# A two-stage retention and mixture-of-experts kernel: the DMA queue's order, the first step's order and its PSUM banks, and the place of one addition on VectorE

**Trace summary.** One profiled execution on the slowest core, in us unless ns is written; L12 is line 12 of the kernel. 1 busy time (PEld: TensorE's weight loads), 2 busy tenths in 40 slices (PEclk: granted clock), 3 DMA queues, 4 the chain that ended last, 5 costly groups with the idle time before them and its releaser, 6 DMA issues.

```text
span 326.4 us, 8935 instructions
## 1 busy us (share of the span) xinstructions
PE 289.1 (89%) x3662; PEld 225.1 (69%) x3662; DVE 222.1 (68%) x569; ACT 178.7 (55%) x257; POOL 205.2 (63%) x165
## 2 busy tenths in 40 slices
PE   8996848899999949999699977999799969995995
PEld 5662637678877838778487756877587758873784
DVE  2858517996689355992769808695679738983784
ACT  2445354556756337563583628746484547572872
POOL 3027385977966917769378655679588636570643
PEclk9999768999999977999899997999999997998999
DMA  7354230313110351004410061101520052005201
GB/s 240 103 159 133 65 134 2 132 59 122 50 37 4 100 193 54 14 2 141 154 65 2 20 210 67 66 2 43 188 66 2 4 173 89 33 4 186 104 0 64
DMA packets 13577, 26.80 MB, mean 82 GB/s; under 512 B 1120, under 2 KB 6624, under 8 KB 13536
## 3 DMA queue, kind: packets, MB, share of 16 engines
q1 hardware_dynamic: 13536, 26.23, 24.5%
HBM read 24.00 MB, written 2.23 MB: 80 GB/s over the span
## 4 chain that ended last, share of the span: by engine, by line
PE 48%; issue 18%; POOL 16%; DMA 6%; DVE 5%; ACT 3%; SPq 2%; POOLq 1%; DVEq 0%; ACTq 0%
POOL act_lo L1058 14%; PE h_ps L320 6%; PE y_ps L335 5%; PE y_ps L341 5%; PE h_ps L321 5%; PE h_ps L322 5%; PE y_ps L336 4%; DMA scale<-scratch 4%; DMA scratch<-combine_t 2%; PE bank L468 2%; DVE x_all L678 2%; PE bank L401 2%; PE bank L499 1%; PE bank L508 1%; PE bank L480 1%
## 5 line engine op out<-in xcount | busy, mean ns | idle before, releaser
L1058 POOL TENSOR_TENSOR act_lo<-act_f,act_hi 128x512 fp32r<-128x512 f32 x112 | 145.3, 1319 | 78.9 <-ACT act_f L944 78.6
L752 DVE SCALAR_TENSOR_TENSOR act_s<-h_ps,scale 128x1024 f32<-128x1024 f32 x64 | 77.9, 1218 | 62.3 <-DMA scale<-scratch 47.7
L939 ACT ACTIVATE act_hi<-act_s 128x1024 fp32r<-128x1024 f32 x64 | 67.8, 1060 | 69.4 <-DVE act_s L752 69.2
L944 ACT ACTIVATE act_f<-act_s 128x1024 f32<-128x1024 f32 x64 | 66.8, 1044 | 0.0
L320 PE MATMUL h_ps<-x_hi,w_lo 128*128 128x512 f32 x128 | 56.1, 438 | 6.0 <-DVE act_s L752 4.0
L335 PE MATMUL y_ps<-act_hi,w_lo 128*128 128x512 f32 x128 | 55.9, 436 | 0.0
L321 PE MATMUL h_ps<-x_lo,w_hi 128*128 128x512 f32 x128 | 52.2, 408 | 0.0
L336 PE MATMUL y_ps<-act_hi,w_hi 128*128 128x512 f32 x128 | 52.2, 407 | 0.0
L322 PE MATMUL h_ps<-x_hi,w_hi 128*128 128x512 f32 x128 | 52.1, 407 | 0.0
L341 PE MATMUL y_ps<-act_lo,w_hi 128*128 128x512 f32 x128 | 41.8, 409 | 0.1
L320 PEld LDWEIGHTS h_ps<-x_hi,w_lo 128*128 128x128 f32 x128 | 25.4, 198 | 12.8 <-DVE act_s L752 4.5
(11 more groups left out here) (125 smaller groups left out, 412.0 us busy)
## 6 DMA issues: line engine op xcount, KB each, us to landing
scale<-scratch SPq DMA_DIRECT2D x32, 512.0 KB, 3.8
x_t_in<-x_tr SPq DMA_DIRECT2D x8, 256.0 KB, 4.2
x_all<-x SPq DMA_DIRECT2D x8, 256.0 KB, 4.1
out<-out_sb SPq DMA_DIRECT2D x8, 256.0 KB, 2.0
scale<-w SPq DMA_DIRECT2D x1, 768.0 KB, 5.0
cst<-constants SPq DMA_DIRECT2D x1, 417.0 KB, 5.0
cst<-constants SPq DMA_DIRECT2D x1, 256.0 KB, 2.8
scale<-w SPq DMA_DIRECT2D x1, 256.0 KB, 5.9
```

The source lines that it names most:

```text
L752: nc.vector.scalar_tensor_tensor(out=act_s[:, u % 2], in0=h_ps[:, u % 2], scalar=0.0, in1=scale[:, f % 2, e].unsqueeze(1).to_broadcast([P, ...
L939: nc.scalar.activation(act_hi[:, u % 4], act_s[:, u % 2], ACT.Square).then_inc(act_hi_ready, 1)
L944: nc.scalar.activation(act_f[:, u % 2], act_s[:, u % 2], ACT.Square).then_inc(act_f_ready, 1)
L1058: nc.gpsimd.tensor_tensor(act_lo[:, u % 4, n], act_f[:, u % 2, n], act_hi[:, u % 4, n].bitcast(F32), ALU.subtract).then_inc(pool_low_ready, 1)
```

**Starting point.**

| | before |
|---|---|
| median of 3 runs | 327.1 us (326.84 to 328.75) |
| profiled execution, its own time | 328.22 us |
| its span, first to last instruction | 326.4 us |
| mean granted TensorE clock | 0.953 |
| TensorE matmul (PE) busy | 289.1 us (89%) |
| VectorE (DVE) busy | 222.1 us (68%) |
| ScalarE (ACT) busy | 178.7 us (55%) |
| GpSimd (POOL) busy | 205.2 us (63%) |
| chain that ended last, by engine | PE 48%, issue 18%, POOL 16%, DMA 6%, DVE 5% |

**Computes.**

```python
# x: (2, 2048, 128) fp32; 8 heads of 16; retention in chunks of 64; 8 experts, top 2, hidden 256
def step(S, c):                      # _retention, over the chunks of a sequence
    qc, kc, vc = c
    attn = jnp.einsum('bhid,bhjd->bhij', qc, kc) * D            # D: decay by distance, causal
    o_intra = jnp.einsum('bhij,bhje->bhie', attn, vc)
    o_inter = jnp.einsum('bhid,bhde->bhie', qc * decay_q, S)
    S_new = decay_s * S + jnp.einsum('bhjd,bhje->bhde', kc * decay_k, vc)
    return S_new, o_intra + o_inter

n = layernorm(x)
x = x + retention(n @ Wq, n @ Wk, n @ Wv) @ Wo
m = layernorm(x)
top_w, top_i = top_k(softmax(m @ Wg), 2); top_w = top_w / sum(top_w)
combine = sum(one_hot(top_i) * top_w)                           # (tokens, experts)
h = square(relu(einsum('td,edh->teh', m, W1)))
x = x + einsum('te,ted->td', combine, einsum('teh,ehd->ted', h, W2))
```

**Modification.** The queue now stores the roots of tile f+1 and issues the first two of its broadcast loads ahead of the store of the result of tile f-1. The last two broadcast loads stand at the head of the next round of the queue, ahead of the loads of tile f+4. The conditions of each transfer are as before. VectorE does the addition of the attention output for tile f+1 ahead of the first scaling of step f, rather than behind it. Ahead of the first step, the projections of tile 2 are no longer done: they move into the slots of step 0, as in the later steps, with their copies on ScalarE and VectorE. The centering of the W1 pieces takes turns between two PSUM banks, tile 0's routing and tile 1's chunk products get other banks, and the first expert product, with tile 1's chunk products, stands among the pieces. Ahead of low pieces 2 to 4, GpSimd waits for the roots.

```diff
         def chunk_bank(s, c):
-            return (h_bank[2], h_bank[3])[c] if s == 1 else (bank1[:], bank2[:])[c]
+            return (bank1[:], bank2[:])[c]
+        def route_bank(s):
+            return bank0[:] if s == 0 else bank1[:]
+        def piece_bank(i):
+            return bank0[:] if i in (2, 4) else y_ps[:]
 ...
-            def scales(s):
+            def store_roots(s):
                 sp.wait_ge(root_t_ready, s + 1)
 ...
                 sp.dma_start(scratch[s % 2].rearrange("(r p) -> r p", p=P), combine_t[:]).then_inc(root_stored, DMA)
                 sp.wait_ge(root_stored, DMA * (s + 1))
-                if s == 1:
+            def load_scale(s, j):
+                if j == 0 and s == 1:
                     sp.wait_ge(piece_low, PIECES)
                     sp.wait_ge(w2_low, 4)
-                for j in range(PARTS):
-                    if j == 0 and s >= 2:
-                        sp.wait_ge(act_s_ready, EXPERTS * (s - 1))
-                    if j == 1 and 1 <= s and s + 1 < TILES:
-                        sp.wait_ge(av_done, s + 2)
-                    if j >= 2:
-                        sp.wait_ge(act_s_ready, EXPERTS * s + 2 * j - 3)
+                elif j == 0 and s >= 2:
+                    sp.wait_ge(act_s_ready, EXPERTS * (s - 1))
+                elif j == 1 and 1 <= s and s + 1 < TILES:
+                    sp.wait_ge(av_done, s + 2)
+                elif j >= 2:
+                    sp.wait_ge(act_s_ready, EXPERTS * s + 2 * j - 3)
 ...
-            scales(0)
+            store_roots(0)
+            load_scale(0, 0)
+            load_scale(0, 1)
             for f in range(TILES):
-                if f >= 1:
-                    store(f - 1)
+                load_scale(f, 2)
+                load_scale(f, 3)
                 if f + 4 < TILES:
                     load(f + 4)
                     load_transposed(f + 4)
                 if f + 1 < TILES:
-                    scales(f + 1)
+                    store_roots(f + 1)
+                    load_scale(f + 1, 0)
+                    load_scale(f + 1, 1)
+                if f >= 1:
+                    store(f - 1)
 ...
                 if u == 0:
                     pe.wait_ge(piece_low, 1)
+                    pe.wait_ge(attn_ready, PAIRS + 2)
+                elif u == 1:
                     pe.wait_ge(attn_ready, 2 * PAIRS)
-                elif u == 1:
-                    pe.wait_ge(o_t_ready, 2)
 ...
-                    if f >= 1 and n == 1:
+                    if n == 1:
                         project_qk(a)
-                    if f >= 1 and n == 3:
+                    if n == 3:
                         transpose_k(a)
-                    if f >= 1 and n == 4:
+                    if n == 4:
                         project_v(a)
 ...
             center_piece(1)
             route(0)
-            project_qk(2)
+            state_updates(1)
             center_piece(2)
-            transpose_k(2)
             center_piece(3)
+            w1_product(0, 0)
             center_piece(4)
+            outputs_within(1, (0, 1))
             transpose_roots(0)
-            w1_product(0, 0)
-            state_updates(1)
-            project_v(2)
-            outputs_within(1, (0, 1, 2, 3))
+            w1_product(0, 1)
+            outputs_within(1, (2, 3))
             outputs_before(1)
-            w1_product(0, 1)
 ...
             spread_roots(0)
-            decay_q(2)
-            decay_k(2)
-            statistics(2, 0)
             mask_updates(1)
             scan_states(1)
+            statistics(2, 0)
             for f in range(TILES):
                 a, p, u = f + 2, f + 1, EXPERTS * f
+                if p < TILES:
+                    add_attention(p)
                 scale_h(f, 0)
                 low(u - 1)
                 if p < TILES:
-                    add_attention(p)
                     statistics(p, 1)
 ...
             copy_roots(0)
-            copy_v(2)
-            high_qk()
             high_second()
             copy_o(1)
-            high_x_t(3)
+            mask_q(2)
+            copy_k(2)
+            high_qk()
 ...
             root_shares(0)
+            pool.wait_ge(combine_ready, 1)
             low_piece(2)
             low_piece(3)
             low_piece(4)
             root_variance(2, 0)
+            low_second()
             low_qk()
-            low_second()
-            low_x_t(3)
```

More of the change, by code:

```diff
@@ L247, in scales @@
                 sp.wait_ge(root_stored, DMA * (s + 1))
-                if s == 1:
+            def load_scale(s, j):
+                if j == 0 and s == 1:
                     sp.wait_ge(piece_low, PIECES)
                     sp.wait_ge(w2_low, 4)
-                for j in range(PARTS):
-                    if j == 0 and s >= 2:
-                        sp.wait_ge(act_s_ready, EXPERTS * (s - 1))
-                    if j == 1 and 1 <= s and s + 1 < TILES:
-                        sp.wait_ge(av_done, s + 2)
-                    if j >= 2:
-                        sp.wait_ge(act_s_ready, EXPERTS * s + 2 * j - 3)
-                    part = slice(j * row // PARTS, (j + 1) * row // PARTS)
-                    sp.dma_start(scale[:, s % 2].rearrange("p e n -> p (e n)")[:, part],
-                                 scratch[s % 2, part].partition_broadcast(P)).then_inc(scale_loaded[s % 2][j], DMA)
+                elif j == 0 and s >= 2:
[4 more added lines that the diff above has]
+                    sp.wait_ge(act_s_ready, EXPERTS * s + 2 * j - 3)
+                part = slice(j * row // PARTS, (j + 1) * row // PARTS)
+                sp.dma_start(scale[:, s % 2].rearrange("p e n -> p (e n)")[:, part],
+                             scratch[s % 2, part].partition_broadcast(P)).then_inc(scale_loaded[s % 2][j], DMA)
             def store(s):
@@ L357, in center_piece @@
                     pe.wait_ge(w1_loaded, DMA)
-                    pe.wait_ge(piece_whole, 2)
+                    pe.wait_ge(logits_ready, 1)
                 else:
-                    pe.wait_ge(piece_whole, i)
+                    pe.wait_ge(piece_whole, i - 1)
                 whole = wg_in if i == 0 else w1_in[:, 2 * i - 2:2 * i].rearrange("p e h -> p (e h)")
-                pe.matmul(y_ps[:, 0:whole.shape[1]], cst[:, C_CENTER:C_CENTER + P], whole,
+                pe.matmul(piece_bank(i)[:, 0:whole.shape[1]], cst[:, C_CENTER:C_CENTER + P], whole,
                           start=True, stop=True).then_inc(piece_done, 1)
@@ L371, in project_qk @@
                 else:
-                    pe.wait_ge(o_t_ready, 1 if s == 2 else s)
+                    pe.wait_ge(o_t_ready, s)
+                    pe.wait_ge(root_t_ready, s - 1)
                     if s == 2:
-                        pe.wait_ge(k_d_ready, 1)
-                    else:
-                        pe.wait_ge(root_t_ready, s - 1)
+                        pe.wait_ge(piece_whole, 1 + PIECES)
                 if s < 3:
@@ L444, in state_updates @@
                 elif s == 1:
-                    pe.wait_ge(attn_ready, 2 * PAIRS)
+                    pe.wait_ge(x_hi_ready, 1)
                 else:
@@ L487, in project_out @@
                     pe.wait_ge(second_loaded, DMA)
-                elif s == 1:
-                    pe.wait_ge(logits_ready, 1)
                 pe.wait_ge(o_t_ready, s + 1)
@@ L503, in route @@
                 pe.wait_ge(x_sum_ready, s + 1)
-                pe.wait_ge(x_hi_ready, s + 1)
                 if s == 0:
                     pe.wait_ge(piece_whole, 1)
+                else:
+                    pe.wait_ge(x_hi_ready, s + 1)
                 for g in range(GROUPS):
-                    last = pe.matmul(bank1[:, EXPERTS * g:EXPERTS * (g + 1)], x_sum[:, s % SUM_RING, P * g:P * (g + 1)],
+                    last = pe.matmul(route_bank(s)[:, EXPERTS * g:EXPERTS * (g + 1)], x_sum[:, s % SUM_RING, P * g:P * (g + 1)],
                                      wg_whole[:], start=True, stop=True)
@@ L514, in transpose_roots @@
                 if s == 0:
-                    pe.wait_ge(piece_whole, 1 + PIECES)
+                    pe.wait_ge(piece_whole, PIECES)
                 else:
@@ L685, in shift_logits @@
                 dve.wait_ge(router_done, s + 1)
-                l_ps = bank1[:, 0:GROUPS * EXPERTS].rearrange("p (g e) -> p g e", e=EXPERTS)
+                l_ps = route_bank(s)[:, 0:GROUPS * EXPERTS].rearrange("p (g e) -> p g e", e=EXPERTS)
                 nc.vector.tensor_reduce(top[:], l_ps, AX_X, ALU.max).then_inc(top_ready, 1)
@@ L808, in _ @@
                 if p < TILES:
-                    add_attention(p)
                     statistics(p, 1)
-                if f >= 1 and a < TILES:
+                if a < TILES:
                     decay_q(a)
@@ L866, in high_piece @@
                 hi, whole = (w[:, 2 * i - 2:2 * i].rearrange("p e h -> p (e h)") for w in (w1_hi, w1_in))
-                nc.scalar.copy(hi, y_ps[:])
-                nc.scalar.copy(whole, y_ps[:]).then_inc(piece_whole, 1)
```

(6 more changed lines are left out.)

**After the run.** Faster: a run takes 11.3% less time than it did.

The changed kernel takes 290.83 us (median of 4 runs, 288.7 to 292.43) against 327.44 us before; the ratio is 0.8873, 95% interval 0.8807 to 0.8939. The profiled execution took 291.39 us with a span of 289.6 us and a mean granted TensorE clock of 0.994.

A forecast was written before the change was run, and what follows sets the result against it. The prediction took the step boundaries, where the roots' DRAM trip stands behind the result's store, as the bound. Boundary terms of 31 us less 6 us for new waits, plus 3 us at the start: 327 - 25 - 3 = 299 us, range 288 to 311.

The forecast's parts named there:

- VectorE's wait for the roots of the experts' weights: At six step boundaries, VectorE idles before the first scaling: 45.5 us, 7.6 us each, predicted to go almost wholly.
- the start: Ahead of step 1: about 3 us gained, as roots skip tile 2's copies but its products return in step 0.
- the deduction for new waits: In the steps: 6 us taken from 31 us, since TensorE will meet keys and copies that are not ready.
- The terms of the boundaries: At step boundaries: TensorE's idle time, slow matmuls behind the gaps and the last two steps' extra, 31 us together.
- 16.9 us of idle TensorE: Before the transpose needing the addition: TensorE's own loss of 16.9 us, with the addition no longer blocked by late scaling.
- about 10 us of slow matmuls behind the gaps: Behind six boundary gaps: matmul pairs take 1.05 rather than 0.63 us, 1.5 to 2 us each, about 10 us.
- about 4 us in the last two steps: In the last two steps: fewer attention products to fill gaps, so about 4 us more gained.
- The estimated need of about 33 us a step: In each step: TensorE has about 33 us of work, an estimate given with the new waits.
- The strongest way to be slower that the prediction named: In every step VectorE waits for the output projection, step 0 loses some 5 us: about 332 us; slower by over 1%: 0.03.

**Why the prediction was right in the main and short in size.**

The prediction named the boundaries of the steps as the bound, said that the new queue order would take away VectorE's wait for the roots of the experts' weights, which come back from DRAM by broadcast loads, and forecast 299 us with a range of 288 to 311 us. Measured were 290.83 us, inside the range, with a gain of 36.6 us where 28 us were forecast. Of the 8 us between them, about 5 us are the start and about 4 us the deduction for new waits.

**The main cause is the queue's order.** With this order alone on the kernel before, the time fell from 327.59 us to 298.21 us, 29.4 us of the 36.6 us; with it taken out of the changed kernel the time went back up to 321.38 us. Before, the roots stood behind a store that waits for VectorE's last addition of the step, so their trip began when they were needed: at the boundary of steps 1 and 2 the store left at 108.67, the roots at 111.70, and the scaling ran at 118.05. Now the roots leave in mid-step, at 94.56. The page "DMA: Bandwidth & Descriptors" of the Trainium skill, in its section "Anatomy of one DMA — SWDGE (gpsimd) path", states that DMA engines don't wait on semaphores and that such a wait takes place on the issuing sequencer ahead of dispatch. The trace of SyncE's queue agrees: before, it stood 136.7 us at the result's store waiting for VectorE, and everything behind it in program order stood too; in the changed kernel it stands 22.9 us there, and 97.8 us at the roots' store until ScalarE has made them.

**The terms of the boundaries were about right, the deduction was too large.** The prediction put together 16.9 us of idle TensorE, about 10 us of slow matmuls behind the gaps and about 4 us in the last two steps, 31 us. From TensorE's first expert product of step 1 to the end, the traces show 28.7 us, and 30.1 us with the queue's order alone: in the changed kernel TensorE's idle time fell from 23.6 us to 4.1 us, and its busy time by 9.1 us as the granted clock rose from 0.96 to 1.00. (1.2 of the 16.9 us stood in step 0 and stayed there with the queue's order alone, so the boundaries had 15.7 us of this wait.) A gap thus cost more than its length, since TensorE came back from it at the lower level: at the boundary of steps 1 and 2 the granted clock was 0.50 from 119.1 to 125.8, and a pair of matmuls took 1.05 us there and 0.63 us ahead of the gap. The step that missed is the 6 us taken off for new waits. New waits did come, TensorE's for the keys among them, but they were worth about 2 us and came from the addition's new place: from the same mark to the end the changed kernel takes 221.4 us, and 219.5 us with the addition back behind the first scaling. Step 2 of the changed kernel is busy on TensorE for 33.05 of 33.20 us. The estimated need of about 33 us a step was right, and it was the very reason to expect steps of that length with little further deduction.

**The start was mis-sized: forecast 3 us, measured 8.1 us in the traces up to TensorE's first expert product of step 1 (76.37 to 68.24), and 9.6 to 11.2 us by runs that have the new queue order with the old first step.** A second profiled execution of the changed kernel reached that product at 66.57. The prediction saw that the roots come earlier (they were stored at 32.91 rather than 34.94) and set the work of tile 2 in step 0 against it. It didn't see that the old first step had idle room and a slow TensorE: up to step 1, TensorE was busy for only 64.5 of 78.1 us, and in step 0 the granted clock was 0.91, after a stop of 3.4 us in tile 1's attention products and a wait for the projection of tile 1. Step 0 took 36.4 us without tile 2's projections and takes 32.4 us with them; other products moved ahead of it in turn, and it has 431 matmul records rather than 440. Which of the first step's parts (banks, order, the move of tile 2) gives how much was not taken apart; what the traces show of the stop is in the last section.

**The addition's place was credited wrongly.** The prediction took TensorE's 16.9 us of waiting for the addition as loss that the addition's new place would free. It was the late scaling that held it up, so the sum held for another reason than the one given: with the addition back behind the first scaling the changed kernel took 288.66 us, no more than with it ahead (290.83 us, and 290.57 us when timed again), and TensorE was busy in the whole of a step of 32.9 us. With the addition ahead but the old queue order, steps 1 to 7 took 249.6 us against 248.3 us before. The strongest way to be slower that the prediction named, VectorE waiting for the output projection, is real but small: with the new queue order and the old first step, the new place costs 3.8 us (302.03 against 298.21 us), about half of it ahead of step 1, where VectorE waits 11.86 us for the projection, and the rest in later steps of 33.2 us rather than 32.9 us; with the new first step it costs about 2 us, which the traces show and the intervals of the times don't separate from nothing.

**What to carry to other kernels.**

In a queue that issues in program order, a transfer that waits for the end of a step holds up every transfer behind it; put those whose data is ready in mid-step ahead of it, and read the queue's own waits to find them. Count a gap of TensorE with the slower matmuls behind it, and once an engine's need of a step has been added up, take that sum as the new length, and add a new wait to it only where a row names one. A wait named after the instruction just ahead (here the addition) need not be that instruction's fault: here, putting the addition back alone showed that its new place had no share in the gain.

**What was not expected of the hardware.**

In the kernels with the old first step TensorE stopped inside a run of 64 small matmuls, after 46 of them, with no releaser in the profile: 3.37 us in the kernel before, 2.90 us with the queue's order alone, 3.72 us with the addition's new place beside it, and 1.62 us with the queue's order alone and tile 0's loads held back. After it the granted clock of the kernel before was 0.50 from 44.80 to 48.60 us, so the full level was lost by a stop that no semaphore explains.

The likeliest cause is that TensorE waited for its own instructions. The profile lists a DMA queue for instructions, with 29 packets of 16 KB in the whole span, and in each of these kernels one of its packets ends inside the stop:

| kernel | stop of TensorE | packet of the instruction queue |
|---|---|---|
| before | 41.42 to 44.78 | 42.42 to 43.40 |
| the queue's order alone | 42.41 to 45.31 | 43.12 to 44.10 |
| the queue's order and the addition's place | 40.32 to 44.04 | 41.60 to 42.56 |
| the queue's order alone, loads held back | 40.78 to 42.41 | 40.06 to 41.07 |

TensorE goes on 1.2 to 1.5 us after the packet's end in all four. Where the broadcast loads are held back, the packet starts ahead of the stop rather than in it, so the loads seem to delay it. No run was made to test this. In the changed kernel these products (from 34.70) show no such stop; the packets of that queue next to them are at 33.26 to 34.23 and 44.87 to 45.83.
